# Expert down products in three float32r parts, w2 split on the chip, and gathers without empty places

**Trace summary.** One profiled execution on the slowest core, in us unless ns is written; L12 is line 12 of the kernel. 1 busy time (PEld: TensorE's weight loads), 2 busy tenths in 40 slices (PEclk: granted clock), 3 DMA queues, 4 the chain that ended last, 5 costly groups with the idle time before them and its releaser, 6 DMA issues.

```text
span 1061.9 us, 17631 instructions
## 1 busy us (share of the span) xinstructions
PE 976.3 (92%) x6073; PEld 695.7 (66%) x6073; DVE 413.5 (39%) x949; ACT 280.0 (26%) x682; POOL 279.4 (26%) x326
## 2 busy tenths in 40 slices
PE   5998999999999999999999969999999998639895
PEld 2654344377777777777777757777777776438774
DVE  4756533411111111111111145678777875551221
ACT  1222001111221221221211214555555555301100
POOL 2210277021111111111111365334433500002322
PEclk8998999999999999999999998999999998659998
DMA  9959333289999999999999842231223105016890
GB/s 264 290 169 377 141 118 112 69 284 351 342 348 349 343 347 343 346 347 355 340 343 346 283 112 85 58 100 53 69 78 100 52 19 181 18 34 216 285 325 18
DMA packets 75690, 223.27 MB, mean 210 GB/s; under 512 B 11377, under 2 KB 15813, under 8 KB 75136
## 3 DMA queue, kind: packets, MB, share of 16 engines
q1 hardware_dynamic: 48908, 163.98, 45.5%
q0 software_dynamic: 13696, 35.43, 10.7%
q10 hardware_dynamic: 13044, 23.31, 6.2%
HBM read 187.99 MB, written 37.56 MB: 212 GB/s over the span
## 4 chain that ended last, share of the span: by engine, by line
PE 66%; DMA 8%; POOL 8%; issue 7%; DVE 6%; ACT 2%; SPq 0%; POOLq 0%; DVEq 0%; ACTq 0%
PE ps L964 21%; PE ps L974 18%; PE ps L1026 6%; PE ps L893 6%; PE ps L1085 4%; POOL area_t L674 3%; DMA area_w<-in_ctxT 3%; PE ps L1104 3%; DMA area_h<-x3rows,outcur 2%; PE ps L1111 2%; POOL clo_odd L691 2%; PE ps L1012 2%; PE ps L993 1%; DMA area_q<-in_ctxT 1%; DMA out<-area_h,outcur 1%
## 5 line engine op out<-in xcount | busy, mean ns | idle before, releaser
L964 PE MATMUL ps<-area_t,area_w 128*128 128x128 f32 (+1 forms) x2160 | 251.3, 278 | 6.0 <-DVE area_t L1415 6.0
L964 PEld LDWEIGHTS ps<-area_t,area_w 128*128 128x128 f32 (+1 forms) x2160 | 246.5, 185 | 7.0 <-issue 7.0
L974 PE MATMUL ps<-area_w,area_t 128*128 128x512 f32 (+1 forms) x480 | 219.5, 593 | 0.0
L1415 DVE COPY area_t<-ps 128x512 f32<-128x512 f32 x84 | 58.0, 690 | 351.6 <-PE ps L893 351.6
L630 POOL DMA_INDIRECT area_t<-xrows,idcur x72 | 68.1, 946 | 349.2 <-DVE idcur L1417 325.2
L974 PEld LDWEIGHTS ps<-area_w,area_t 128*128 128x128 f32 (+1 forms) x480 | 85.1, 191 | 76.6 <-issue 76.5
L751 ACT ACTIVATE area_t<-ps 128x256 f32<-128x256 f32 x80 | 30.7, 384 | 200.0 <-PE ps L964 200.0
L757 ACT ACTIVATE area_t<-ps 128x512 f32<-128x512 f32 x70 | 41.8, 597 | 156.1 <-PE ps L974 156.1
L1026 PE MATMUL ps<-area_h,area_s 128*128 128x448 f32 (+1 forms) x192 | 77.0, 557 | 0.3 <-DVE lg L1496 0.3
L893 PEld LDWEIGHTS ps<-ident,area_t 128*128 128x128 f32 x336 | 42.0, 141 | 48.9 <-issue 47.3
L829 ACT ACTIVATE area_h<-ps,nmax 112x375 f32<-112x375 f32 x128 | 71.8, 574 | 0.0
(11 more groups left out here) (237 smaller groups left out, 1192.0 us busy)
## 6 DMA issues: line engine op xcount, KB each, us to landing
area_w<-in_w SPq DMA_DIRECT2D x70, 704.0 KB, 6.0
area_w<-in_w SPq DMA_DIRECT2D x70, 512.0 KB, 4.8
yrows<-area_t ACTq DMA_DIRECT2D x70, 256.0 KB, 5.9
area_w<-in_w2l SPq DMA_DIRECT2D x70, 192.0 KB, 6.1
yrows<-zeros SPq DMA_DIRECT2D x1, 10752.0 KB, 36.4
area_w<-in_ctxT SPq DMA_DIRECT2D x12, 750.0 KB, 13.2
area_w<-in_gate SPq DMA_DIRECT2D x10, 704.0 KB, 5.2
area_w<-in_up SPq DMA_DIRECT2D x10, 704.0 KB, 6.4
```

Of the source, the lines that this page charges most:

```text
L964: last = pe.matmul(bank[(2, 6)[n] + z][0:w, j * P:(j + 1) * P], w1[:, z, n, c * I + c0:c * I + c0 + w], xgT[:, z, c * P:(c + 1) * P], star ...
L974: last = pe.matmul(bank[4 + z], hT[0:w, z, j * P:(j + 1) * P], rhs, start=(j == 0), stop=(j == 2))
L1415: dve.tensor_copy(xgT[:, z, :], bank[z]).then_inc(L.s.xT_ready, 1)
```

**Old kernel.**

- median of 3 runs: 1068.46 us (1067.6 to 1077.15)
- profiled execution: 1063.65 us, span 1061.9 us
- PE, DVE, ACT, POOL busy over the span: 92%, 39%, 26%, 26%
- mean granted TensorE clock: 0.956
- chain that ended last: PE L964 (up), PE L974 (down): 21%, 18%
- L757, ScalarE's copy of 128x512 out of PSUM: x70, 597 ns each
- loads of a tile in layer 0: w1, w2, w2l: x70 each, 704, 512, 192 KB
- store of a tile's result in layer 0: x70, 256 KB
- loads of gate and of up in layer 1: x10 each, 704 KB
- layer 0's loop, layer 1's loop: about 212 to 606 us, about 956 us to the end

**Computes.**

```python
# layer 0, I = 352
router_logits = x @ gate_w.T
probs = jax.nn.softmax(router_logits, axis=-1)
topk_w, topk_idx = jax.lax.top_k(probs, K)               # K = 6
topk_w = topk_w / jnp.sum(topk_w, axis=-1, keepdims=True)
combine = jnp.sum(jax.nn.one_hot(topk_idx, E, dtype=x.dtype) * topk_w[..., None], axis=1)
h = jax.nn.silu(jnp.einsum('th,eih->tei', x, experts_w1))
y = jnp.einsum('tei,ehi->teh', h, experts_w2)
routed_out = jnp.einsum('teh,te->th', y, combine)
...
# layer 1, I = 352, the first of two experts only
gate = jnp.einsum('th,eih->eti', x, gate_w)
up = jnp.einsum('th,eih->eti', x, up_w)
act = jax.nn.silu(gate) * up
out_e = jnp.einsum('eti,ehi->eth', act, down_w)
out = jnp.einsum('eth,te->th', out_e, combine)
```

**Patch.** The down products h w2 become three float32r products, hhi w2hi + hhi w2lo + hlo w2hi, added in the same PSUM bank: nine matmuls of 512 columns for three. ScalarE writes w2hi (a copy rounded to float32r), VectorE writes w2lo = w2 - w2hi, and the same two parts of h. The parts of w2 have buffers of their own, a set for each tile of the pair, so the raw w2 is requested again once it is split. In layer 0 the table of ids now marks empty places with an index out of range, so the gather leaves them out, as layer 1 did before; VectorE clears xg once ahead of it. ScalarE starts layer 0's tiles only once the shared expert's products are made.

```diff
--- before.py
+++ after.py
@@ -27,7 +27,7 @@
 SCH = [(c, min(P, SH - c)) for c in range(0, SH, P)]
 TH = T // 2
 EPS = 1e-5
-FREE, FREE_DMA = 2, 16
+FREE, FREE_DMA, FREE_PARTS = 2, 16, 6
 MAGIC = 1.5 * 2.0 ** 23
 NOBODY = 1024
 NEG = 1e30
@@ -87,7 +87,11 @@
         self.id_staged = sem("id_staged")
         self.logits_ready = sem("logits_ready")
         self.rows_stored = sem("rows_stored")
-        self.sil_ready = sem("sil_ready") if gated else None
+        self.h_exact = sem("h_exact") if gated else None
+        self.h_high = sem("h_high")
+        self.sil_ready = sem("sil_ready")
+        self.w2_high = sem("w2_high")
+        self.w2_split = sem("w2_split")
         self.up_done = sem("up_done")
         self.xT_ps = sem("xT_ps")
         self.xT_ready = sem("xT_ready")
@@ -357,11 +361,15 @@
         ctxT0 = area_w.again().take(P, Z * DC * M).rearrange("p (z c m) -> p z c m", z=Z, c=DC)
 
 
+        with ExitStack() as part_ctx:
+            parts(part_ctx, "before_h", [P, 3 * 2 * D])
+            hhi = parts(part_ctx, "hhi", [P, 2, 3 * P])
+            hlo = parts(part_ctx, "hlo", [P, 2, 3 * P])
         area_t = Area(sb("area_t", [P, 3 * 2 * D + 2 * 2 * 3 * P]))
         xg = area_t.take(P, 2 * D).rearrange("p (z d) -> p z d", z=2)
         xgT = area_t.take(P, 2 * D).rearrange("p (z d) -> p z d", z=2)
         ysb = area_t.take(P, 2 * D).rearrange("p (z d) -> p z d", z=2)
-        hT = area_t.take(P, 2 * 3 * P).rearrange("p (z d) -> p z d", z=2)
+        area_t.take(P, 2 * 3 * P)
         sg = area_t.take(P, 2 * 3 * P).rearrange("p (z d) -> p z d", z=2)
         sc = area_t.again().take(S, 2 * M).rearrange("p (z m) -> p z m", z=2)
         probT = area_t.take(MP, 2 * MC * S).rearrange("p (z c t) -> p z c t", z=2, c=MC)
@@ -400,6 +408,12 @@
         iotap = area_s.take(S, P)
 
 
+        with ExitStack() as part_ctx:
+            w2hi = [None, None]
+            w2lo = [None, None]
+            for z in range(2):
+                w2hi[z] = parts(part_ctx, f"w2hi{z}", [P, 3 * D])
+                w2lo[z] = parts(part_ctx, f"w2lo{z}", [P, 3 * D])
         area_h = Area(sb("area_h", [P, DC * T + len(SCH) * TH + 2 * TH]))
         xnT_all = area_h.take(P, DC * T).rearrange("p (c t) -> p c t", c=DC)
         at_hs = area_h.at
@@ -422,7 +436,8 @@
         oT = area_h.take(P, DC * S)
         sdiag = area_h.take(S, S)
         sxb = area_h.take(P, S)
-        x3g = area_h.again().take(P, 2 * D).rearrange("p (z d) -> p z d", z=2)
+        area_h.at = 2 * 2 * 3 * D
+        x3g = area_h.take(P, 2 * D).rearrange("p (z d) -> p z d", z=2)
 
 
         layers = []
@@ -549,7 +564,7 @@
                         for n, src in enumerate((a["gate"], a["up"]) if L.gated else (a["w1"],)):
                             sp.dma_start(w1[:, z, n, :], src[e]).then_inc(L.s.w1[z], 16)
                     for z, e in enumerate(experts):
-                        sp.wait_ge(L.s.down_done, FREE + 2 * i + z - 1)
+                        sp.wait_ge(L.s.w2_split, FREE_PARTS + 6 * i + 3 * z - 3)
                         alone(sp)
                         sp.dma_start(w2[:, z, :], a["down" if L.gated else "w2"][e]).then_inc(L.s.w2[z], 16)
                         sp.dma_start(w2l[:, z, :], a["downl" if L.gated else "w2l"][e]).then_inc(L.s.w2[z], 16)
@@ -613,7 +628,7 @@
                         alone(pool)
                         pool.indirect_dma_start(
                             out=idtab, out_offset=bass.IndirectOffsetOnAxis(ap=L.rowi[:, c:c + 1], axis=0),
-                            in_=tokid[0:S, b:b + 1], in_offset=None).then_inc(s.ids_scattered, 16)
+                            in_=awayid[0:S, b:b + 1], in_offset=None).then_inc(s.ids_scattered, 16)
 
             def gather_tiles(L):
                 pool.wait_ge(L.s.rows_stored, FREE_DMA + (32 if L.gated else 16) * B)
@@ -621,15 +636,10 @@
 
                 def gather(z):
                     alone(pool)
-                    if L.gated:
-                        pool.indirect_dma_start(
-                            out=xg[:, z, :], out_offset=None, in_=L.xrows,
-                            in_offset=bass.IndirectOffsetOnAxis(ap=idcur[:, z:z + 1], axis=0),
-                            bounds_check=T - 1, oob_is_err=False).then_inc(L.s.gathered[z], 16)
-                    else:
-                        pool.indirect_dma_start(
-                            out=xg[:, z, :], out_offset=None, in_=L.xrows,
-                            in_offset=bass.IndirectOffsetOnAxis(ap=idcur[:, z:z + 1], axis=0)).then_inc(L.s.gathered[z], 16)
+                    pool.indirect_dma_start(
+                        out=xg[:, z, :], out_offset=None, in_=L.xrows,
+                        in_offset=bass.IndirectOffsetOnAxis(ap=idcur[:, z:z + 1], axis=0),
+                        bounds_check=T - 1, oob_is_err=False).then_inc(L.s.gathered[z], 16)
 
                 for z in range(2):
                     pool.wait_ge(L.s.id_staged, z + 1)
@@ -723,7 +733,7 @@
 
             for sem in (*L0.s.y_stored, L0.s.rows_stored, L1.s.rows_stored):
                 act.nop().then_inc(sem, FREE_DMA)
-            for sem in (L0.s.h_ready, L0.s.y_copied, L1.s.y_copied, s.out_free):
+            for sem in (L0.s.y_copied, L1.s.y_copied, s.out_free):
                 act.nop().then_inc(sem, FREE)
             def weigh(L):
 
@@ -742,15 +752,15 @@
                     act.wait_ge(L.s.y_zeroed, 16)
                 with act.Fori(0, pairs(act, L)) as i:
                     for z in range(2):
+                        act.wait_ge(L.s.w2[z], 32 * (i + 1))
+                        act.wait_ge(L.s.down_done, FREE + 2 * i + z - 1)
+                        for j, (c0, w) in enumerate(ICH):
+                            raw = w2[:, z, j * D:(j + 1) * D] if j < 2 else w2l[:, z, :]
+                            act.activation(w2hi[z][0:w, j * D:(j + 1) * D], raw, ACT.Copy).then_inc(L.s.w2_high, 1)
                         act.wait_ge(L.s.up_done, FREE + 2 * i + z + 1)
-                        if L.gated:
-                            act.wait_ge(L.s.h_ready, FREE + 2 * i)
-                        else:
-                            act.wait_ge(L.s.down_done, FREE + 2 * i)
-                        dst = sg if L.gated else hT
-                        act.activation(dst[:, z, 0:2 * P], bank[2 + z][:, 0:2 * P], ACT.Silu)
-                        act.activation(dst[0:96, z, 2 * P:3 * P], bank[2 + z][0:96, 2 * P:3 * P], ACT.Silu).then_inc(
-                            L.s.sil_ready if L.gated else L.s.h_ready, 1)
+                        act.wait_ge(L.s.down_done, FREE + 2 * i)
+                        act.activation(sg[:, z, 0:2 * P], bank[2 + z][:, 0:2 * P], ACT.Silu)
+                        act.activation(sg[0:96, z, 2 * P:3 * P], bank[2 + z][0:96, 2 * P:3 * P], ACT.Silu).then_inc(L.s.sil_ready, 1)
                     for z in range(0 if L.gated else 2):
                         act.wait_ge(L.s.down_done, FREE + 2 * i + z + 1)
                         act.wait_ge(L.s.y_stored[z], FREE_DMA + 16 * i)
@@ -808,6 +818,7 @@
             for dst, src in ((bvb, a["bv"].broadcast_to([S, D])), (bpb, a["bp"].broadcast_to([S, D]))):
                 act.dma_start(dst, src).then_inc(s.att_w_loaded, 16)
             act.dma_start(ctxT1[0][:, :, 0:M], a["ctxT"][0]).then_inc(s.ctxT1[0], 16)
+            act.wait_ge(s.shared_ps, FREE + B)
             tiles(L0)
             act.nop().then_inc(s.tiles_through, 1)
 
@@ -966,12 +977,17 @@
                                                      start=(c == 0), stop=(c == DC - 1))
                         last.then_inc(L.s.up_done, 1)
                     for z in range(2):
-                        pe.wait_ge(L.s.h_ready, FREE + 2 * i + z + 1)
-                        pe.wait_ge(L.s.w2[z], 32 * (i + 1))
+                        pe.wait_ge(L.s.h_high, 2 * i + z + 1)
+                        pe.wait_ge(L.s.w2_high, 6 * i + 3 * z + 3)
                         pe.wait_ge(L.s.y_copied, FREE + 2 * i)
-                        for j, (c0, w) in enumerate(ICH):
-                            rhs = w2[0:w, z, j * D:(j + 1) * D] if j < 2 else w2l[:, z, :]
-                            last = pe.matmul(bank[4 + z], hT[0:w, z, j * P:(j + 1) * P], rhs, start=(j == 0), stop=(j == 2))
+                        for n, (h, w2p) in enumerate(((hhi, w2hi), (hhi, w2lo), (hlo, w2hi))):
+                            if n == 1:
+                                pe.wait_ge(L.s.w2_split, FREE_PARTS + 6 * i + 3 * z + 3)
+                            if n == 2:
+                                pe.wait_ge(L.s.h_ready, 2 * i + z + 1)
+                            for j, (c0, w) in enumerate(ICH):
+                                last = pe.matmul(bank[4 + z], h[0:w, z, j * P:(j + 1) * P], w2p[z][0:w, j * D:(j + 1) * D],
+                                                 start=(j + n == 0), stop=(j == 2 and n == PARTS - 1))
                         last.then_inc(L.s.down_done, 1)
 
                         turn(i + 1, z)
@@ -1286,8 +1302,10 @@
```

(46 more changed lines are left out.)

**Effect.** New time over old: 1.0135, so slower.

The changed kernel takes 1084.26 us (median of 20 runs, 1072.43 to 1094.63), the kernel before 1067.84 us (20 runs). The ratio is 1.0135, interval 1.0105 to 1.0165: 1.35% slower, where 1038 us was forecast. The profiled execution took 1094.00 us, span 1092.2 us, and is one of the slowest. What follows compares stages by their own length. Both loops are measured on TensorE in the timeline: starts and ends of the up products and of the last turn.

What follows compares the result with a forecast made beforehand. The prediction took layer 0's expert loop as bound by TensorE, with DMA as full. Savings of 27 us in layer 0 and 4 in layer 1, less 1 for clearing xg, gave 30 us: 1038 us, range 1027 to 1053.

Steps and rivals of the forecast that it cites:

- Nine float32r products: Down products of both expert loops: nine take 2.07 us where three float32 ones took 2.58, 0.51 us less per tile.
- DMA was to hold a pair at 10.6 us: Layer 0's expert loop: at 345 to 355 GB/s a pair needs 10.5 to 10.8 us; 10.6 taken, 27 us saved.
- Leaving the empty places out: Layer 0's gathers: 5,376 of 8,960 rows are real, so 0.1 MB of 1.97 MB per tile goes, 5%.
- The splits were to stay off the path: Expert tiles: added copies of 0.6 us and subtractions of 0.65 us leave ScalarE and VectorE at 7 to 8 us per pair.
- The added work: Per tile: three ScalarE copies, about 0.6 us each; three VectorE subtractions, about 0.65 us each, and about 1.1 us for h.
- Layer 1 was to gain 3 to 4 us: Layer 1's 10 tiles: 5 us saved by the same sum, part taken back by gathers and loads, leaving 3 to 4.
- Clearing xg: One clearing of xg for layer 0's gathers, forecast to cost up to 1 us once.
- The strongest way to the other side: ScalarE waits in order for late w2, delaying the down product: pairs of 11.9 us, 1086 us; slower given 0.06.

**Why the prediction was wrong.**

The main cause of the slowdown lies in layer 1, in a line that the forecast passed over. VectorE stages the ids of the rows to which results are added, and the change moved that staging behind three splits of w2 and the split of h. The gather that needs it starts about 2.5 us later, lands after the down products, and holds VectorE, and through it the next pair's up product: TensorE idles 4.4 to 5.5 us ahead of each of the last four pairs, where before it idled 3.2 and 2.4 us ahead of two of them. Layer 1's loop took 109.7 us instead of 94.8. With the staging alone put back to just behind the product with Silu, the loop took 95.0 us and the kernel 1069.4 us, as long as the kernel before (ratio 1.000, 0.996 to 1.004) and 15 us under the changed one.

The forecast missed by 46 us. By the loops' own lengths, some 27 us of it are layer 0's, where the forecast gain did not come, and some 19 us layer 1's, where 15 us were lost for 4 gained.

Point by point:

- Nine float32r products were to take 2.07 us for 2.58. Right in mechanism, and close in size: 2.18 us from first start to turn, and a pair that waits for nothing takes 10.4 us, forecast 10.34.
- DMA was to hold a pair at 10.6 us, which saves 27 us in layer 0. This step failed. The first to the last up product took 386.8 us, as before (386.4), 11.4 us per pair on average. The forecast had the right resource and the wrong size, for two reasons. First, the requests: SyncE waits for the second tile's up product before it asks for the first tile's w2, although that buffer is free once split, and then has some 2 MB issued in one go, of which the last took 9 us to land in one pair. With the first tile's w2 asked for ahead of the second w1, the stage took 373.6 us, 13 us less. Second, throughput: with that repaired too, DMA ran at 337 to 342 GB/s with a share of 0.97 to 0.99. A pair moves 3.72 MB (2 x 1,920 KB less the empty places), which is 10.9 to 11.0 us at that rate; measured 373.4 us / 34 = 11.0. The forecast took 351 GB/s for its 10.6 us, and no long stretch of the loop had shown more than 345. Nor was 345 a limit that had been seen: TensorE was busy without a gap there, so it is the rate that the loop asked for. With 0.34 MB less per pair (most of the last rows of w2 left out) the stage took 356.8 us, 10.5 us per pair, close to the 10.4 us that TensorE sets. So 13 us were lost to the order of requests and up to 17 us to throughput; the transfer that was cut short is also the one that the splits wait for last, so a part of the 17 us may be its landing time.
- Leaving the empty places out was to take 5% off the bytes. Right: with them gathered again, layer 0's stage took 397.4 us instead of 386.8.
- The splits were to stay off the path, as both engines are busy 7 to 8 us per pair. The added work was sized about right (620 and 685 ns a piece). Busy in the changed kernel were 5.4 us per pair on ScalarE and 7.1 us on VectorE; for ScalarE the forecast's own terms, 60.54 us in 300 before and six copies of 0.6 us, come to 5.9 us and not to 7 to 8. The conclusion was wrong: an engine that works in order can be half idle and still be late with one piece. This is the step in which layer 1 was lost. In layer 0 the splits are on the path whenever w2 is late: in one pair ScalarE idled 4.45 us until w2 landed, its copies, Silu and VectorE's splits followed, and TensorE idled 2.46 us. Another order did not help by itself: with Silu put ahead of w2's copies on ScalarE, every pair took 11.9 to 12.0 us, since VectorE then came to h only behind w2's split.
- Layer 1 was to gain 3 to 4 us. It lost 15. TensorE's idle time in the loop went from 5.6 to 19.3 us (stretches of the loop less the busy time), the up products took 5.8 us more in sum at a lower granted clock behind those gaps, and the rest of the loop gave back about 4.5 us. The clock was in none of the terms. With the staging and the requests both put right the loop took 91.7 us, 3.1 us under the kernel before, which is the gain that was forecast.
- Clearing xg was to cost up to 1 us. The clearing itself took 0.91 us, but the stage around it was 2.7 us longer (89.9 us instead of 87.2): TensorE waited 1.0 us more for the ids that VectorE writes behind it, and then ran part of the way at the lower level of its clock. In the one trace where the granted clock there stayed at 1.00 the stage took 88.2 us, 1.0 us more than before.
- The strongest way to the other side had been put at 1086 us, by w2 landing late in layer 0 alone, at 11.9 us per pair. The measured time was 1084 us, and the agreement is luck: w2 did land late, but the pairs took 11.4 us on average, and the loss came from layer 1.

With both orders repaired the kernel took 1050.9 us (ratio 0.983, 0.977 to 0.990), so the arithmetic change gains time, and the gain is about half of the 30 us forecast.

The Trainium skill, DMA: Bandwidth & Descriptors, section "Where 436 GB/s comes from", puts the limit for transfers between HBM and SBUF at about 358 GB/s per core. An estimate from it is 3.72 MB / 358 GB/s = 10.4 us per pair, no slower than TensorE. The traces of the loop stay under that figure, at most 342 GB/s over a long stretch with both repairs, which makes 10.9 us, and the measurement decides. A store to HBM with nothing beside it ran at 404 to 411 GB/s, above the 358, so that figure is no limit for every transfer between the two in this case.

Open: why DMA moved 345 GB/s at a share of 0.98 in the loop before and 337 to 342 at about the same share afterwards. The new SBUF traffic of ScalarE and VectorE, and the packets of rows that the gathers leave out, which count but move nothing, are candidates. With the empty places gathered again the stage moved 332 GB/s at a share of 0.95. Scaled to a full share, an estimate, that is some 350 GB/s, between some 352 in the kernel before (342 at 0.97) and some 343 in the changed kernel (326 at 0.95), so the gathers can be a part of it at most; the traffic of the splits was not tried by itself.

**What to carry to other kernels.**

When work is added to an engine that runs in order, don't compare its busy time with the period; go down its list and ask, for each small instruction that starts a transfer, what now stands ahead of it, and when the transfer's reader comes up. Where TensorE and DMA are both full, size a cut in TensorE time by what the bytes allow at the highest rate that a long stretch has shown; a higher rate is a hope (here 351 GB/s was taken, and 337 to 342 came). When a buffer is freed earlier, move its request ahead of the waits in the queue that issues it as well, or the earlier release may buy little: here that order was worth 13 us.

**What the runs showed of the hardware that was not expected.**

- Behind a gap of 4.4 to 5.5 us TensorE's up products of a pair took 12.3 to 13.8 us instead of 10.8 at full clock, the granted clock being 0.87 over such a pair. Shorter gaps did it in part of the cases: behind 1.8 to 3.2 us, in four kernels, the up products took 12.3 to 12.5 us five times and 10.9 us once. Ahead of layer 0's loop, a gap of 1.75 us was followed by a drop of the granted clock in six of seven traces with the change. In a loop with few, long bursts a gap thus costs up to 3 us beside itself.
- In layer 1's loop ScalarE of the changed kernel loads a table ten times, 1.28 us each, where the kernel before did it five times; layer 0's loop has no such load in either kernel. The forecast had no term for these loads, and what they cost was not tried by itself.
- Rows that a gather leaves out still count as packets: 13,696 on GpSimd's queue in both kernels, with 35.43 MB before and 27.58 MB after. Their time shrank with the bytes, from 10.7% to 8.4% of the engines' span.
- The store of zeros to HBM (10,752 KB) ahead of layer 0 runs at 404 to 411 GB/s in its full slices, against 345 GB/s at most over the loop's long stretches. The DMA rate of the kernel before, in 40 slices of the first 125 us:

```profile
...
GB/s 111 343 256 275 254 308 235 337 248 302 268 367 264 313 267 290 278 271 267 182 245 160 209 7 86 136 381 296 364 404 409 409 410 404 411 409 358 12 0 0
...
```
